# Residual adds as matmuls and ScalarE copies, a GLU product from PSUM and a four-term softplus in a Mamba block with two FP4 feed-forward layers

### Which function is being tuned?

```python
def fp4_quant_dequant(x):          # blocks of 16
    scale = max(max|x_block| / 6, 1e-12)
    return nearest_of_grid(|x| / scale) * sign(x) * scale

def ffn(x):                        # 128 -> 352 -> 128
    h = silu(fp4_linear(x, w_gate)) * fp4_linear(x, w_up)
    return fp4_linear(h, w_down)

def mamba(x):                      # d_inner 256, 16 states, 4 taps
    xi, z = split(x @ in_proj_w.T)
    xc = silu(causal_conv(xi) + conv_b)
    dt_raw, B, C = split(xc @ x_proj_w.T)
    dt = softplus(dt_raw @ dt_proj_w.T + dt_proj_b)
    h_t = exp(dt_t * A) * h_(t-1) + dt_t * xc_t * B_t      # scan over t
    y = sum_n h_t * C_t + xc * D
    return (y * silu(z)) @ out_proj_w.T

x = x + 0.5 * ffn(layernorm(x))
x = x + mamba(layernorm(x))
x = x + 0.5 * ffn(layernorm(x))
```

### Which lines change?

The adds of the three residuals leave VectorE: TensorE adds an extra matmul with the identity (or twice the identity) to the accumulation, and ScalarE copies the result out, with a scale of 0.5 for the feed-forward layers. These copies stand among ScalarE's fills; the fill `dA(k, 7, 0)` now stands ahead of the copy of dt. ScalarE no longer copies `up` out of PSUM; VectorE multiplies silu(gate) by `up` in PSUM, tile by tile: between scans 1 and 3 where a round has four tiles, behind chunk 4 where it has two. The correction term of softplus, (1+e) - 1 - e, is no longer a step of VectorE: ScalarE forms (1+e) - 1, and TensorE's sum has four terms in place of three. That sum now stands ahead of the sum of chunk 3's states. Declarations of tiles and semaphore names are left out.

```diff
--- before.py
+++ after.py
...
@@ -486,9 +486,8 @@
 
             def gate_up(k, t):
                 act.wait_ge(S["gu_ps"], tiles_before(k.i - 2) + (t - k.body[0] + 1))
-                g, u = gu_banks[(t - k.body[0]) % 2]
+                g, _ = gu_banks[(t - k.body[0]) % 2]
                 nc.scalar.activation(sg[:, t, :], g[:, 0:FI], ACT.Silu).then_inc(S["g_evac"], 1)
-                nc.scalar.copy(up[:, t, :], u[:, 0:FI]).then_inc(S["u_evac"], 1)
 
             def hidden_piece(k, q):
 
...
@@ -555,22 +554,38 @@
 
                     act.wait_ge(S["sp_exp"], pr)
                     act.wait_ge(S["sp_relu"], pr)
-                    nc.scalar.activation(a_ps[:], sp_exp[:], ACT.Identity, bias=1.0).then_inc(S["sp_one"], 1)
+                    nc.scalar.activation(sp_kept[:], sp_exp[:], ACT.Identity, bias=1.0).then_inc(S["sp_one"], 1)
                     nc.scalar.activation(sp_ln[:], sp_exp[:], ACT.Ln, bias=1.0).then_inc(S["sp_ln"], 1)
+                    act.wait_ge(S["sp_one"], pr)
+                    nc.scalar.activation(sp_kept[:], sp_kept[:], ACT.Identity, bias=minus_one[:, 0:1]).then_inc(S["sp_kept"], 1)
                 if k.end:
                     for q in range(NF):
                         hidden_piece(k, q)
 
 
+                if k.tail:
+                    act.wait_ge(S["o_ps"], tails(i))
+                    nc.scalar.copy(fx[n][:, TS:NT, :], g_ps[:, 0:TS * DM].rearrange("p (t d) -> p t d", d=DM)
+                                   ).then_inc(S["x2_ok"], 1)
                 dA(k, 6, 0)
                 dA(k, 6, 1)
+                if k.end:
+
+                    ea, eb = k.end
+                    act.wait_ge(S["down_ps"], feeds(i - 3))
+                    if ea == 0:
+                        last = nc.scalar.activation(x1[(n + 2) % RING][:], f_ps[:, 0:TS, :], ACT.Copy, scale=0.5)
+                    if eb == NT:
+                        wait_past(act, "y_out", 16 * (i - 5))
+                        last = nc.scalar.activation(yo[n % 2][:], f_ps[:, TS:NT, :], ACT.Copy, scale=0.5)
+                    last.then_inc(S["f_res"], 1)
+                dA(k, 7, 0)
                 if k.prep:
                     act.wait_ge(S["dt_sum"], pr)
                     nc.scalar.copy(dt[1 - par][:], a_ps[:]).then_inc(S["dt_ok"], 1)
                 if k.head:
                     act.wait_ge(S["x_trans"], feeds(i - 1))
                     nc.scalar.copy(xqT[:, ha * P:hb * P], u_ps[:, ha * P:hb * P]).then_inc(S["x_evac"], 1)
-                dA(k, 7, 0)
                 if k.body:
                     magnitude(h_m[:, a:b], h_xn[:, a:b], "h", feeds(i - 2))
                 dA(k, 7, 1)
...
@@ -653,6 +668,7 @@
                     last = nc.vector.tensor_scalar(diagD[:, hh, :], ident[:], D_t[:, hh:hh + 1], None, ALU.mult)
                 last.then_inc(S["dtw_ok"], 1)
                 nc.vector.tensor_scalar(minus_ident[:], ident[:], -1.0, None, ALU.mult).then_inc(S["dtw_ok"], 1)
+                nc.vector.tensor_scalar(two_ident[:], ident[:], 2.0, None, ALU.mult).then_inc(S["dtw_ok"], 1)
                 dve.wait_ge(S["wt_sb"], NH)
                 for hh in range(NH):
                     nc.vector.tensor_scalar(dtT[:, hh, :], dtw_row[:], xpT[:, hh, 0:1], None, ALU.mult
...
@@ -712,6 +728,22 @@
                                              dBx[c % 2][:, j].rearrange(flat), 0.0, ALU.mult, ALU.add
                                              ).then_inc(S["scan_ok"], 1)
 
+            def h_late(k):
+
+                if k.body and k.body[1] - k.body[0] == TS:
+                    for q in range(TS):
+                        h_product(k, q)
+
+            def h_tile(k, q):
+                if k.body and k.body[1] - k.body[0] == NT:
+                    h_product(k, q)
+
+            def h_product(k, q):
+
+                t = k.body[0] + q
+                dve.wait_ge(S["g_evac"], tiles_before(k.i - 2) + (q + 1))
+                nc.vector.tensor_tensor(h[:, t, :], sg[:, t, :], gu_banks[q % 2][1][:, 0:FI], ALU.mult).then_inc(S["u_evac"], 1)
+
             def iteration(k):
                 i, n, pr = k.i, k.n, preps(k.i)
                 if k.start:
...
@@ -736,8 +768,10 @@
                     scales(x_am[:, a:b], x_sc[:, a:b], x_inv[:, a:b], "x", F)
                 scan_state(k, 1, 1)
 
+                h_tile(k, 0)
                 scan_state(k, 2, 0)
                 dBx_chunk(k, 3)
+                h_tile(k, 1)
                 if k.tail:
 
                     dve.wait_ge(S["y_acc"], chunks(i - 1, NC - 1))
...
@@ -746,27 +780,24 @@
                 scan_state(k, 2, 1)
 
                 scan_state(k, 3, 0)
+                h_tile(k, 2)
                 dBx_chunk(k, 4)
+                h_tile(k, 3)
                 scan_state(k, 3, 1)
 
                 scan_state(k, 4, 0)
                 dBx_chunk(k, 5)
                 scan_state(k, 4, 1)
+                h_late(k)
                 if k.body:
-                    dve.wait_ge(S["g_evac"], tiles_before(i - 2) + (bb - ba))
                     dve.wait_ge(S["u_evac"], tiles_before(i - 2) + (bb - ba))
-                    nc.vector.tensor_tensor(h[:, ba:bb], sg[:, ba:bb], up[:, ba:bb], ALU.mult).then_inc(S["h_ready"], 1)
-                    block_max(h_am[:, ba:bb], h[:, ba:bb], "h_ready", "h_amax", BF)
+                    nc.vector.tensor_reduce(h_am[:, ba:bb].rearrange("p t b -> p (t b)"), blocks(h[:, ba:bb]), AX.X, ALU.max,
+                                            apply_absolute_value=True).then_inc(S["h_amax"], 1)
 
                 scan_state(k, 5, 0)
                 dBx_chunk(k, 6)
                 if k.fresh:
                     add_big(x_xn[:, a:b], x_m[:, a:b], x_q[:, a:b], "x", F)
-                if k.prep:
-
-                    dve.wait_ge(S["sp_one"], pr)
-                    nc.vector.scalar_tensor_tensor(sp_lost[:], a_ps[:], -1.0, sp_exp[:], ALU.add, ALU.subtract
-                                                   ).then_inc(S["sp_lost"], 1)
                 if k.fresh:
                     take_big(x_m[:, a:b], x_q[:, a:b], "x", F)
                 scan_state(k, 5, 1)
...
@@ -776,23 +807,6 @@
 
                 scan_state(k, 6, 0)
                 dBx_chunk(k, 7)
-                if k.tail:
-
-                    dve.wait_ge(S["o_ps"], tails(i))
-                    nc.vector.tensor_tensor(fx[n][:, TS:NT, :], g_ps[:, 0:TS * DM].rearrange("p (t d) -> p t d", d=DM),
-                                            x1[(n - 1) % RING][:], ALU.add).then_inc(S["x2_ok"], 1)
-                if k.end:
-
-                    ea, eb = k.end
-                    dve.wait_ge(S["down_ps"], feeds(i - 3))
-                    if eb == NT:
-                        wait_past(dve, "y_out", 16 * (i - 5))
-                        last = nc.vector.scalar_tensor_tensor(yo[n % 2][:], f_ps[:, TS:NT, :], 0.5,
-                                                              fx[(n - 3) % RING][:, TS:NT, :], ALU.mult, ALU.add)
-                    if ea == 0:
-                        last = nc.vector.scalar_tensor_tensor(x1[(n + 2) % RING][:], f_ps[:, 0:TS, :], 0.5,
-                                                              fx[(n - 3) % RING][:, 0:TS, :], ALU.mult, ALU.add)
-                    last.then_inc(S["f_res"], 1)
                 scan_state(k, 6, 1)
                 if k.norm:
                     dve.wait_ge(S["f_res"], feeds(i - 3))
...
@@ -858,7 +872,7 @@
                 for q, (r, n) in enumerate(FCH):
                     turn(GATED + NH * TAPS + q + 1, [w_xn[:, 2 * NF * DM + r:2 * NF * DM + r + n]])
                 pe.wait_ge(S["wt_sb"], TURNED)
-                pe.wait_ge(S["dtw_ok"], NH + 2)
+                pe.wait_ge(S["dtw_ok"], NH + 3)
 
             def sum_states(k, c):
 
...
@@ -976,8 +990,10 @@
                     pe.wait_ge(S["y3_evac"], tails(i))
                     for t in range(TS):
                         for hh in range(NH):
-                            last = nc.tensor.matmul(g_ps[:, t * DM:(t + 1) * DM], y3T[:, hh, t * P:(t + 1) * P],
-                                                    opT[:, hh, :], start=(hh == 0), stop=(hh == NH - 1))
+                            nc.tensor.matmul(g_ps[:, t * DM:(t + 1) * DM], y3T[:, hh, t * P:(t + 1) * P],
+                                             opT[:, hh, :], start=(hh == 0), stop=False)
+                        last = nc.tensor.matmul(g_ps[:, t * DM:(t + 1) * DM], ident[:], x1[(k.n - 1) % RING][:, t, :],
+                                                start=False, stop=True)
                     last.then_inc(S["o_ps"], 1)
                 if k.end:
                     pe.wait_ge(S["h_evac"], (feeds(i - 3) - 1) * NF + 1)
...
@@ -990,22 +1006,25 @@
                     pe.wait_ge(S["h_evac"], feeds(i - 3) * NF)
                     for t in range(ea, eb):
                         for q, (_, rows) in enumerate(FCH):
-                            last = nc.tensor.matmul(f_ps[:, t, :], hqT[0:rows, q, t * P:(t + 1) * P], wdT[0:rows, q, :],
```

(24 more changed lines are left out.)

### Where does the old version spend its time?

The page is one execution under the profiler, slowest core; times in us unless marked ns, Lnnn a source line. Parts: engine busy times, 40 slices in busy tenths (PEclk is TensorE's granted clock), DMA queues, the critical chain, the costliest instruction groups (busy, mean ns, idle before and its releaser), DMA issues. The chain is left out here.

```text
span 805.8 us, 9317 instructions
## 1 busy us (share of the span) xinstructions
PE 581.8 (72%) x2903; PEld 444.9 (55%) x2903; DVE 719.3 (89%) x1031; ACT 524.9 (65%) x1159; POOL 564.2 (70%) x382
## 2 busy tenths in 40 slices
PE   2577777778676768586787777785878868766565
PEld 1254556656564657465665556574756646556443
DVE  7334989999999999999999999999999999989733
ACT  3545767677767666767767676768676667664443
POOL 4331869686868687877778687778787787767532
PEclk9968878889898979899898989798989989787766
DMA  3005142333231513233322315132233224330000
GB/s 82 1 7 184 56 144 99 118 100 119 87 131 55 170 53 123 101 107 118 105 68 89 135 54 168 54 118 100 107 112 107 76 79 146 112 118 15 7 7 20
DMA packets 30060, 73.54 MB, mean 91 GB/s; under 512 B 3291, under 2 KB 13628, under 8 KB 30012
## 3 DMA queue, kind: packets, MB, share of 16 engines
q1 hardware_dynamic: 29024, 72.53, 26.9%
q10 hardware_dynamic: 988, 0.43, 0.2%
HBM read 70.33 MB, written 2.62 MB: 91 GB/s over the span
## 5 line engine op out<-in xcount | busy, mean ns | idle before, releaser
L368 POOL TENSOR_TENSOR hC<-hs,BC 128x1024 f32<-128x1024 f32 x128 | 359.6, 2809 | 30.0 <-DVE hs L711 29.3
L711 DVE TENSOR_TENSOR_SCAN hs<-dA_ps,dBx 128x512 f32<-128x512 f32 x176 | 211.4, 1209 | 6.0 <-ACT dA_ps L463 5.7
L463 ACT ACTIVATE dA_ps<-dt,negA 128x255 f32<-128x255 f32 x352 | 151.8, 467 | 53.5 <-DVE hs L711 53.2
L878 PE MATMUL y_ps<-ident,hC 128*128 128x128 f32 x1024 | 146.2, 290 | 16.3 <-POOL hC L368 16.1
L691 DVE TENSOR_TENSOR dBx<-BC,dtx_ps 128x1024 f32<-128x1024 f32 x128 | 152.8, 1194 | 0.0
L878 PEld LDWEIGHTS y_ps<-ident,hC 128*128 128x128 f32 x1024 | 127.4, 151 | 30.2 <-POOL hC L368 20.7
L711 DVE TENSOR_TENSOR_SCAN hs<-dA_sb,dBx 128x512 f32<-128x512 f32 x80 | 110.0, 1407 | 0.0
L892 PE MATMUL f_ps<-wguT,xqT 128*128 128x352 f32 x64 | 35.8, 651 | 62.5 <-ACT xc L521 62.5
L360 POOL TENSOR_TENSOR x_xn<-x_q,x_sc 128x256 f32<-128x256 f32 (+1 forms) x22 | 18.2, 829 | 80.6 <-DVE x_q L617 80.6
L899 PE MATMUL f_ps<-ident,h_xn 128*128 128x128 f32 (+1 forms) x128 | 24.6, 303 | 63.8 <-ACT hqT L498 50.9
L920 PE MATMUL a_ps<-nT,inT 128*128 128x256 f32 x256 | 70.4, 437 | 0.0
(11 more groups left out here) (144 smaller groups left out, 1194.3 us busy)
## 6 DMA issues: line engine op xcount, KB each, us to landing
BC<-bc_rows SPq DMA_DIRECT2D x64, 1024.0 KB, 6.0
fx<-in_L_attn_x_dram SPq DMA_DIRECT2D x16, 128.0 KB, 2.1
out_dram<-yo SPq DMA_DIRECT2D x16, 128.0 KB, 1.9
bc_rows<-bc SPq DMA_DIRECT2D x16, 32.0 KB, 1.5
in_raw<-in_L_attn_in_proj_w_dram ACTq DMA_DIRECT2D x1, 256.0 KB
sg<-in_L_ffn_w_down_dram SPq DMA_DIRECT2D x1, 176.0 KB, 4.0
sg<-in_L_ffn_w_gate_dram SPq DMA_DIRECT2D x1, 128.0 KB, 3.6
sg<-in_L_ffn_w_up_dram SPq DMA_DIRECT2D x1, 128.0 KB, 3.9
```

Of the source, the lines that this page charges most:

```text
L368: nc.gpsimd.tensor_tensor(hC[b][:], hs[b][:], C.unsqueeze(2).to_broadcast([P, CN, NH, L]), ALU.mult).then_inc(S["hC_ok"], 1)
L463: last = nc.scalar.activation(dst[:, hh, 1:L], dt[p][:, hh, 1:L], ACT.Exp, scale=negA[:, hh, s:s + 1])
L711: nc.vector.tensor_tensor_scan(hs[s][:, j].rearrange(flat), dA.rearrange(flat), dBx[c % 2][:, j].rearrange(flat), 0.0, ALU.mult, ALU.add). ...
L878: last = nc.tensor.matmul(y_ps[:, t, hh * P:(hh + 1) * P], hC[c % RING][:, j, hh, t * P:(t + 1) * P], ident[:], is_transpose=True, start=F ...
```

### How long did it take before?

| what | value |
|---|---|
| time, median of 3 | 808.57 us (806.52 to 808.81) |
| profiled execution | 807.56 us |
| its span | 805.8 us |
| VectorE (DVE) busy | 719.3 us, 89% |
| TensorE (PE) busy | 581.8 us, 72% |
| GpSimd (POOL) busy | 564.2 us, 70% |
| ScalarE (ACT) busy | 524.9 us, 65% |
| DVE busy in 410 to 452 us | 41.50 of 42.00 us |
| one full round, start of L768 to the next start of L768 | 401.95 to 446.66 us |
| dtx product (L805) in the round before the one shown below | starts at 410.10 us |
| residual adds L782, L790, L793, mean of one | 418, 417, 416 ns |
| PE's granted clock in 410 to 452 us | 0.88 |

### What was predicted before the run?

VectorE was taken to bound the steady part, with dtx then waiting for dt. Full rounds +3 us, half rounds +6, last rounds -2 gave +7 us: 815 us predicted, range 796 to 826, chance of slower 0.54.

### Did it help?

Run time went up by 6.1%.

The changed kernel took 857.43 us (median of 4, 856.98 to 858.52) against 808.41 us: ratio 1.0613, 95% interval 1.0594 to 1.0633. It is slower by 49 us; the span of the profiled execution went from 805.8 to 855.2 us.

The account below looks back on a forecast made before the run.

Parts of the forecast that it names:

- the rounds with two tiles: Five half rounds, where dt was taken to bind already: two residual matmuls, +1.2 us each, +6 us together.
- the early products in full rounds: Four h pieces on VectorE delay the scan freeing ScalarE's bank by 1.9 us; claimed just covered before the fill.
- the dt chain: Chain through softplus to dt, awaited by VectorE's dtx product: grows 1.6 us against 1.3 us slack in a full round.
- VectorE's saving: VectorE sheds about 1.2 us in each of ten full rounds: softplus step and three adds go, h pieces add 0.3.
- further ScalarE pass: In the chain to dt: one more ScalarE pass for softplus, +0.5 us.
- down matmuls with the residuals: In the chain to dt: four residual matmuls on TensorE behind the twelve of L993, +0.97 us.
- fourth term: In the chain to dt: a fourth term in TensorE's softplus sum, +0.9 us.
- sum of states, now behind: In the chain to dt: the sum of states now comes behind the softplus sum, -0.7 us.
- The ten full rounds: In each full round dtx starts about 0.3 us later than before; +3 us over ten.
- The last rounds: Rounds at the end, without softplus: they give back 2 us.

### Why was the prediction wrong?

**The main cause.** In five rounds that carry two feed-forward tiles, the product silu(gate) * up stands behind both scans of chunk 4 on VectorE. It reads `up` from PSUM, so now VectorE, no longer ScalarE, sets free the bank that TensorE needs for B and C. TensorE's matmul waits for it (24.9 us in exactly five waits, none before), ScalarE's copy of B and C waits for the matmul, the next fill of exp(dt*A) stands behind that copy, and VectorE's scans wait for the fills (36.4 us, before 5.7 us). With the product moved ahead of the scans in these rounds the kernel took 820.9 us in place of 857.4 us; with the product alone changed, all else as before, it took 843.2 us against 806.8 us. So 35 to 36 us of the 49 us come from it.

**Step that failed: the rounds with two tiles.** The prediction gave them +1.2 us each, +6 us together, from two residual matmuls and the longer softplus sum, and looked at the product only as work of VectorE. These rounds grew by 8.1 us each, 40.6 us together. It had followed how the early pieces of the product, in rounds with four tiles, delay the scan that frees a bank for a fill; it didn't ask who now frees the bank that holds `up`, though the diff shows a separate, late function for the rounds with two tiles. What it did count there was put too high: with the product and the copy of `up` put back as before and the rest of the change kept, the same five rounds grew by 1.3 us together. It assumed that dt binds in all five already; before, dtx waited for dt at the end of only three of them (1.5, 0.8 and 2.1 us).

**Step that held, in part by luck: the early products in full rounds.** The prediction said that the delay of the scans by the four early pieces is just covered. In a full round of the changed kernel the delayed scan was done at 420.17 us and the fill that needs its bank started at 420.47 us; the same two stood 1.2 us apart before (437.37 and 438.60). With the product alone changed, ten full rounds took 441.3 us against 440.3 us, and eight of them 353.8 us against 356.0 us. But two unchanged groups of VectorE instructions ran 15 us shorter in that kernel, which the prediction hadn't counted on. A piece took 505 to 514 ns of busy time, just above the estimate of 0.45 to 0.5 us.

**Step that held in kind and was mis-sized: the dt chain.** The prediction said that the product dtx, which VectorE needs for the next scan, would wait for dt and that VectorE's saving would not come out. VectorE's busy time did fall, by 36 us, and its wait for dt rose from 7.4 to 40.9 us; in most full rounds it is 2.66 us. (The softplus step on VectorE was put at about 0.5 us; in the trace of before the next step starts 0.60 us behind it.) The growth of the chain was put at 1.6 us. Before, the time from the first softplus pass to the copy of dt was 12.19 us in eight of the nine full rounds with four tiles in the down matmuls. In the changed kernel it was 13.7 us in two of the nine, where TensorE's granted clock stayed at 1.00 over the down matmuls, and 15.2 to 15.3 us in the other seven, where it was 0.68 to 0.91. One round of each kind, against one of before:

| part of the chain | forecast, us | at a clock of 1.00, us | at 0.74 to 0.76, us |
|---|---|---|---|
| further ScalarE pass | +0.5 | +0.6 | +0.6 |
| down matmuls with the residuals | +0.97 | +0.90 (2.74 to 3.64) | +2.4 (2.74 to 5.14) |
| fourth term | +0.9 | +0.86 (2.78 to 3.64) | +0.86 (2.78 to 3.64) |
| sum of states, now behind | -0.7 | -0.88 | -0.88 |
| from hqT to the down matmuls | 0 | -0.02 | +0.08 |
| sum | +1.6 (the terms give 1.67) | +1.5 | +3.1 |

So the terms were right at the full clock. The miss is the clock itself, which the prediction left out: in seven of nine rounds the lower clock goes with another 1.5 to 1.6 us on the chain. TensorE was idle for 2.87 to 2.88 us ahead of the down matmuls in all nine, and for 2.71 us in the eight rounds of before that kept 1.00. The Trainium skill (TensorE: Matmul & The Clock Gate, HAM oscillation) describes how gaps in TensorE's work send it back to the lower clock; here gaps of the same length went with both clocks, so the gap alone doesn't explain the fall. What else does is left open. Nor did the clock fall on the whole: over the ten full rounds its mean is 0.90, before 0.88, so that only the place of the low stretches changed.

The ten full rounds lost 8.6 us together, where the prediction had +3 us. The two that kept the full clock grew by 0.3 and 0.4 us each, as forecast; the seven grew by 0.6 to 1.8 us, one of which had the lower clock before as well; the tenth, with two tiles in its down matmuls, lost nothing. With the product put back as before and the rest of the change kept, the kernel took 817.7 us against 806.8 us. That +10.8 us is what the residuals, the softplus, the moved sum and the moved fill cost together; how it divides among them was read from single rounds of traces and not measured by runs of each.

**The chances and the range.** Slower was the likelier side, for a cause, the dt chain, that gives a fifth of the loss. The forecast of 815 us lies close to the 817.7 us of the kernel with the product put back, but by luck: there the five rounds with two tiles gave 1.3 us in place of 6 us, and the ten full ones 6.5 us in place of 3 us. The last rounds, put at -2 us, gave -0.8 us in the changed kernel. The range up to 826 us would have held the kernel with the early product in all rounds, 820.9 us, but not the changed one.

### What carries over to other kernels?

When an operation that empties a PSUM bank moves to another engine, the bank comes free at that operation's place in the new engine's order: for every kind of round, list who waits for that bank and what the mover itself will wait for from them. A chain that returns to the engine it began on (product, matmul, copy, fill, scan) is a loop of waits; here it cost time on the busiest engine though its work shrank. The Trainium skill (Perfetto Trace Analysis, Optimization Strategy) advises to follow a gap on the engine that is being optimized back to what releases it; here that takes three steps, from 3.15 us on the scan over 8.30 us on the copy to 5.14 us on the matmul, and the last one names the instruction to move.

### What did the runs show of the hardware?

TensorE's granted clock from the down matmuls to the softplus sum stayed at 1.00 in two full rounds of the changed kernel and was 0.68 to 0.91 in seven, with the same 2.87 to 2.88 us of idle time ahead of them. It was 0.50 in the stretch just before and at the start of the down matmuls in a round of the kernel without the new product. Six matmul records that take 0.83 us at 2.4 GHz took 1.5 us at the lower clock.
